# Experts by groups of eight sequences, with plain row stores and a fetch per token

## What was changed

The expert stage now goes through four groups of eight sequences, and within a group through the eight experts, in 32 chunks of 640 places. The split weights of all experts stay on chip (`wh` and `wl` have a place for each). The high part of the gate product is the upper half of its fp32 word, read with a stride of two; only the low part is computed. ScalarE moves the output of a chunk out of PSUM, without the probabilities, and it is stored to memory as it is. The router computes for every token the two row numbers and probabilities, so that the side table and its matmuls go. When all eight experts of a group are stored, GpSimd fetches each token's two rows with an indirect DMA, and VectorE weights and adds them and starts the layernorm, one sequence per chunk of the next group. The places of the one-hot matrix are ordered place by expert instead of expert by place. Two upward buffers of three banks replace the former assignment of banks.

```diff
+    G = 8
+    NG = B // G
+    GS = G * CAP
+    SUB = GS // P
+    NB = NG * E
...
-                    sp.dma_start(slot_rows[:, :, bass.ds(bd * CAP, CAP)].rearrange("e a c -> a e c"),
-                                 rows_out[:, :, :]).then_inc(rows_stored, 16)
...
+            def store_y(nb):
+                g, e = nb // E, nb % E
+                sp.wait_ge(eo_a, nb + 1)
+                r0 = 1 + e * GS
+                sp.dma_start(y_rows[g][r0:r0 + GS, :].rearrange("(s p) c -> p s c", p=P), eo[:, nb % 2, :, :])\
+                    .then_inc(y_stored[nb % 2], 16)
...
+            load_expert(1)
+            sp.wait_ge(x1_stored, 16 * B)
+            load_x1(0)
+            load_x1(1)
+            for nb in range(NB):
+                if 2 <= nb + 2 < E:
+                    load_expert(nb + 2)
+                if nb:
+                    store_y(nb - 1)
+                q = nb - E
+                if q >= 2:
+                    store_out(q - 2)
+                if q >= 1:
+                    load_x1(q + 1)
+            store_y(NB - 1)
+            for q in range(NB - E - 2, B):
+                store_out(q)
+                if q + 3 < B:
+                    load_x1(q + 3)
...
-            def add_rows(nb, c, par, cpar):
-                pool.wait_ge(eo_v, nb + 1)
-                for s in range(SUB):
-                    g.indirect_dma_start(
-                        out=acc, out_offset=bass.IndirectOffsetOnAxis(
-                            ap=idx[:, par, c * SUB + s:c * SUB + s + 1], axis=0),
-                        in_=eo[:, cpar, s, :], in_offset=None, compute_op=ALU.add).then_inc(added[cpar], 16)
...
+            for e in range(1, E):
+                split_weights(e)
...
+            def gather(q):
+                gp = q // G
+                if q % G == 0:
+                    for stored in y_stored:
+                        pool.wait_ge(stored, (gp + 1) * E // 2 * 16)
+                if q >= 2:
+                    pool.wait_ge(cv, n(q - 2, CV, "z1"))
                 pool.sem_inc(passed_p, 1)
+                for k in range(K_TOP):
+                    for h in range(2):
+                        g.indirect_dma_start(
+                            out=yg[:, q % 2, k, h, :], out_offset=None, in_=y_rows[gp],
+                            in_offset=bass.IndirectOffsetOnAxis(ap=idx[:, q, k, h:h + 1], axis=0))\
+                            .then_inc(gathered[q % 2], 16)
...
+            pool.wait_ge(zero_stored, NG * 16)
+            pool.wait_ge(idx_v, 1)
+            gather(0)
+            for q in range(B):
+                if q + 1 < B:
+                    gather(q + 1)
+                rstd_c(q)
...
+                def one_hot():
                     dve.wait_ge(zv, n(bz, ZV, "dpa"))
-                    v.tensor_scalar(dp[:, :, :], dpa[:, :, :], -1.0, None, ALU.add).then_inc(zv, 1)
-                def one_hot():
-                    dve.wait_ge(zv, n(bz, ZV, "dp"))
                     if since(bz, 1):
                         dve.wait_ge(dt, prev(bz, DT, "l1"))
                     for h in range(2):
-                        v.tensor_tensor(onehot[:, h, :, :],
-                                        iota_c[:, :].rearrange("p (o c) -> p o c", o=1).to_broadcast([P, E, CAP]),
-                                        dp[:, h, :].rearrange("p (e o) -> p e o", o=1).to_broadcast([P, E, CAP]),
+                        v.tensor_tensor(onehot[:, h, :, :], iota_c[:, :, :],
+                                        dpa[:, h, :].rearrange("p (o e) -> p o e", o=1).to_broadcast([P, CAP, E]),
                                         ALU.is_equal).then_inc(zv, 1)
-                def slot_info(q):
-                    if isinstance(bd, int) and bd == 0:
-                        dve.wait_ge(setup_p, 3)
-                    dve.wait_ge(dt, n(bd, DT, f"i{q}"))
-                    if since(bd, 1):
-                        dve.wait_ge(rows_stored, bd * 16)
-                    v.tensor_tensor(rows_out[:, 4 * q:4 * q + 4, :],
-                                    p_d[0:NAUX, 0:HALF].rearrange("p (e c) -> p e c", c=CAP),
-                                    aux_mask[0:NAUX, 4 * q:4 * q + 4, :], ALU.mult).then_inc(dv, 1)
...
+            def gate_chunk(nb):
+                p = nb % 2
                 for k in range(FK):
+                    u = nb * FK + k
+                    dve.wait_ge(silu_a, u + 1)
+                    if nb >= 2 and k == 0:
+                        dve.wait_ge(down_t, nb - 1)
                     rows = P if k < 3 else FT
+                    h3 = up[k % 2][:, GS:2 * GS] if k < 3 else up[1][0:FT, 0:GS]
+                    v.tensor_tensor(g32[0:rows, p, k, :], sil[0:rows, k % 2, :], h3, ALU.mult).then_inc(gate_v, 1)
                     if k:
+                        low_part(nb, k - 1)
+            def low_part(nb, k):
+                p, rows = nb % 2, P if k < 3 else FT
+                dve.wait_ge(gate_v, nb * FK + k + 1)
+                low = gl[:, p, k, :] if k < 3 else g_hl[FT:2 * FT, p, k, :, 1]
+                v.tensor_tensor(low, g32[0:rows, p, k, :], g_hl[0:rows, p, k, :, 1], ALU.subtract).then_inc(low_v, 1)
+            def combine(q):
+                p = q % 2
+                dve.wait_ge(gathered[p], (q // 2 + 1) * 4 * 16)
+                dve.wait_ge(x1_loaded[p], (q // 2 + 1) * 16)
+                if q >= NZ:
+                    dve.wait_ge(out_stored[q % NZ], q // NZ * 16)
+                for h in range(2):
+                    ins = v.scalar_tensor_tensor(out=zc[:, q % NZ, h, :], in0=yg[:, p, 0, h, :],
+                                                 scalar=prob[:, q, h, 0:1], in1=x1c[:, p, h, :],
+                                                 op0=ALU.mult, op1=ALU.add)
+                ins.then_inc(cv, 1)
+            def combine_second(q):
+                p = q % 2
+                dve.wait_ge(cv, n(q, CV, "z0"))
+                for h in range(2):
+                    ins = v.scalar_tensor_tensor(out=zc[:, q % NZ, h, :], in0=yg[:, p, 1, h, :],
+                                                 scalar=prob[:, q, h, 1:2], in1=zc[:, q % NZ, h, :],
+                                                 op0=ALU.mult, op1=ALU.add)
+                ins.then_inc(cv, 1)
...
+            for nb in range(NB):
+                q = nb - E - 1
+                if q >= 0:
+                    combine(q)
+                gate_chunk(nb)
+                if q >= 0:
+                    combine_second(q)
+                    statistics_c(q)
+                low_part(nb, FK - 1)
+                if q >= 0:
+                    variance_c(q)
+            for q in range(NB - E - 1, B):
+                combine(q)
+                combine_second(q)
+                statistics_c(q)
+                variance_c(q)
...
+            def chunk(nb):
+                for k in range(FK):
+                    u = nb * FK + k
+                    act.wait_ge(up_t, u + 1)
+                    if u >= 2:
+                        act.wait_ge(gate_v, u - 1)
                     rows = P if k < 3 else FT
+                    h1 = up[k % 2][:, 0:GS] if k < 3 else up[1][FT:P, 0:GS]
                     a.activation(sil[0:rows, k % 2, :], h1, ACT.Silu).then_inc(silu_a, 1)
+            def evacuate(nb):
+                act.wait_ge(down_t, nb + 1)
+                if nb >= 2:
+                    act.wait_ge(y_stored[nb % 2], nb // 2 * 16)
+                a.activation(eo[:, nb % 2, :, :].rearrange("p s m -> p (s m)"), down_ps[:, 0:GS], ACT.Copy)\
+                    .then_inc(eo_a, 1)
...
+            for nb in range(NB):
+                chunk(nb)
+                if nb:
+                    evacuate(nb - 1)
+                if nb >= E + 2:
+                    scale_c(nb - E - 2)
+            evacuate(NB - 1)
+            for q in range(NB - E - 2, B):
+                scale_c(q)
...
-                    m = NAUX if part == "i" else C
-                    src = {"i": aux, "h": x1h, "l": x1l}[part]
+                    src = {"h": x1h, "l": x1l}[part]
                     for h in range(2):
-                        ins = t.matmul(p_d[0:m, 0:HALF], src[:, o, h, :],
-                                       onehot[:, h, 4 * q:4 * q + 4, :].rearrange("p e c -> p (e c)"),
+                        ins = t.matmul(p_d[:, 0:HALF], src[:, o, h, :],
+                                       onehot[:, h, HC * q:HC * (q + 1), :].rearrange("p c e -> p (c e)"),
                                        start=(h == 0), stop=(h == 1))
...
+            def up_half(nb, e, k, part):
+                g = nb // E
+                u = nb * FK + k
+                if u >= 2 and part == 0:
+                    pe.wait_ge(gate_v, u - 1)
+                w0 = (k + 3 * part) * P if k < 3 else 6 * P
+                lo, hi = part * GS, (part + 1) * GS
+                while lo < hi:
+                    end = min(hi, (lo // 512 + 1) * 512)
+                    o_ = up[k % 2][:, lo:end]
+                    s0 = g * GS + lo - part * GS
```

(149 more changed lines are left out.)

486 lines of the change are left out of this document (131 added, 355 removed).

## The computation

```python
x = layernorm(x + attention(x))            # 16 heads, causal, elu + 1 feature maps
w = softmax(x @ gate_w.T)                  # 8 experts, the top 2 are chosen
count = cumsum(one_hot(top2), axis=tokens) # within one sequence
kept = count <= 80                         # capacity of an expert in one sequence
y = sum over kept choices of w[e] * ((silu(x @ w1[e]) * (x @ w3[e])) @ w2[e])   # 128 -> 448 -> 128
out = layernorm(x + y)
```

## Where the time went without the edit

| what | value |
|---|---|
| median of 3 runs | 1083.65 us |
| lowest and highest run | 1081.9 us, 1085.42 us |
| span of the profiled execution | 1075.7 us |
| TensorE busy | 888.2 us (83%) |
| VectorE busy | 827.1 us (77%) |
| GpSimd busy | 832.6 us (77%) |
| ScalarE busy | 660.3 us (61%) |

### One profiled run, no edit

The page is one execution under the profiler, slowest core; times in us unless marked ns, Lnnn a source line. Parts: engine busy times, 40 slices in busy tenths (PEclk is TensorE's granted clock), DMA queues, the critical chain, the costliest instruction groups (busy, mean ns, idle before and its releaser), DMA issues. The chain is left out here.

```text
span 1075.7 us, 31881 instructions
## 1 busy us (share of the span) xinstructions
PE 888.2 (83%) x9024; PEld 571.0 (53%) x9064; DVE 827.1 (77%) x1993; ACT 660.3 (61%) x1506; POOL 832.6 (77%) x928
## 2 busy tenths in 40 slices
PE   4888898988989989899898967997989889898900
PEld 2656565665665656566566632554555546455500
DVE  4599888988898888988888964876868677685625
ACT  4667777777776777767777744554545445454408
POOL 6778788787887888878878752878787787888754
PEclk9997666666676676766767657999989899998955
DMA  0030000000000000000010001334343343423355
GB/s 28 22 99 19 23 27 16 21 26 21 27 16 21 27 21 27 16 21 27 16 32 16 24 13 39 56 31 60 31 63 56 34 58 30 59 26 33 31 117 220
DMA packets 66892, 41.55 MB, mean 39 GB/s; under 512 B 14666, under 2 KB 64588, under 8 KB 66844
## 3 DMA queue, kind: packets, MB, share of 16 engines
q0 software_dynamic: 23040, 10.50, 10.7%
q1 hardware_dynamic: 43804, 30.46, 9.4%
HBM read 19.68 MB, written 21.25 MB: 38 GB/s over the span
## 5 line engine op out<-in xcount | busy, mean ns | idle before, releaser
L619 POOL DMA_INDIRECT acc<-eo,idx x160 | 266.8, 1667 | 82.0 <-issue 67.7
L547 POOL TENSOR_TENSOR am<-am 128x512 bf16<-128x512 f32 x192 | 247.1, 1306 | 74.9 <-ACT am L1131 71.7
L728 DVE TENSOR_TENSOR am<-bank,tri 128x512 f32<-128x512 f32 x256 | 171.3, 681 | 36.2 <-PE bank L1358 33.6
L1220 ACT ACTIVATE sil<-bank 128x512 f32<-128x512 f32 (+1 forms) x160 | 95.2, 595 | 124.0 <-PE bank L1508 118.6
L1131 ACT ACTIVATE am<-am 128x512 bf16<-128x512 f32 x256 | 157.5, 623 | 18.0 <-DVE am L728 15.9
L949 DVE TENSOR_TENSOR am<-sil,bank 128x512 f32<-128x512 f32 (+1 forms) x160 | 108.4, 683 | 41.9 <-ACT sil L1220 41.1
L1358 PE MATMUL bank<-qkT 32*128 32x128 bf16 x1024 | 132.1, 291 | 2.6 <-DVE am L728 1.6
L1212 ACT ACTIVATE gh<-am 128x512 bf16<-128x512 f32 (+1 forms) x160 | 99.7, 623 | 50.0 <-DVE am L949 49.2
L1507 PE MATMUL bank<-xdl,wh 128*128 (+1 forms) x280 | 107.9, 385 | 10.9 <-issue 5.9
L1506 PE MATMUL bank<-xdh,wh 128*128 (+1 forms) x240 | 92.3, 384 | 24.2 <-DVE am L949 24.1
L1376 PE MATMUL bank<-vh,am 128*128 128x9 bf16 x1024 | 101.9, 171 | 7.8 <-DVE s L746 3.6
(11 more groups left out here) (164 smaller groups left out, 2292.2 us busy)
## 6 DMA issues: line engine op xcount, KB each, us to landing
wst<-w SPq DMA_DIRECT2D x24, 192.0 KB
xT<-x_t SPq DMA_DIRECT2D x32, 128.0 KB, 2.1
x<-x SPq DMA_DIRECT2D x32, 128.0 KB, 2.1
acc<-x SPq DMA_DIRECT2D x32, 128.0 KB, 1.8
xdh<-acc SPq DMA_DIRECT2D x8, 512.0 KB, 4.1
out<-xdh SPq DMA_DIRECT2D x8, 512.0 KB, 2.8
acc<-eo,idx POOLq DMA_INDIRECT x160, 3.3
acc<-zrow SPq DMA_DIRECT2D x1, 1280.0 KB, 6.9
```

What stands on the lines that cost most here:

```text
L547: g.tensor_tensor(am_hl[:, 1, r, :, :], am32[:, r, :, :], am_hl[:, 0, r, :, :], ALU.subtract)\
L619: g.indirect_dma_start(out=acc, out_offset=bass.IndirectOffsetOnAxis(ap=idx[:, par, c * SUB + s:c * SUB + s + 1], axis=0), in_=eo[:, cpar, ...
L728: v.tensor_tensor(am32[:, r, :, :], p_sc[r % 2][:, :].rearrange("p (j t) -> p j t", j=J), m, ALU.mult).then_inc(yv, 1)
```

## Measured

Change in run time: +7.0%.

The changed kernel takes 1158.56 us (median of 4 runs, 1157.6 to 1159.72) and the kernel before 1082.78 us in the runs beside it; the ratio is 1.0703, with a 95% interval of 1.0661 to 1.0746. It is 76 us slower.

A forecast was written before the change was run, and what follows sets the result against it. The prediction took the attention slots as bound by VectorE and TensorE together. Its terms, minus 40, minus 31, plus 36 and plus 26 us, sum to minus 9 us, 1075 us; likeliest was 1070 us, range 1015 to 1125 us.

The forecast's parts named there:

- The slots: In each of 33 attention slots, work taken off VectorE and TensorE saves 1.2 us: minus 40 us.
- The forecast's way to a slower result: Expert chunks gain nothing, slots bound by TensorE's clock give back only 0.4 us each: about 1132 us; slower overall 0.37.
- The chunks: In the expert stage, 32 chunks of 640 at 10.4 us each take 333 us for 364: minus 31 us.
- The boundaries: At three group boundaries VectorE waits about 12 us for fetched rows ahead of the next gates: plus 36 us.
- The end: After the last group, eight remaining sequences with fetches and inverse root make the stage 82 us for 56: plus 26 us.

## Afterwards

### Why the prediction was wrong

The forecast was 1070 us, faster; measured were 1158.6 us for 1082.8, slower by 76 us. Its sum had four terms: minus 40 us in the 33 slots, minus 31 us in the chunks of the expert stage, plus 36 us at the group boundaries, plus 26 us after the last group.

**The slots: the step that failed.** The forecast read the slots as bound by VectorE and TensorE together, since both were busy for 87% of them, and so turned work taken off these engines into time. Measured, the slots became 71 us longer (657.1 to 728.1 us), while VectorE's busy time in 300 us fell from 261 to 210. The work did go: a one-hot write took 487 ns for 1179. The Trainium skill, "Vector Engine (DVE) Microarchitecture Reference", section 5.1 on the performance modes, has a two-source operation on two-byte operands run at the base rate where one element is read again and again, and two elements at a time where a whole row is; the trace agrees with a step of that kind. The shortest of these writes took 811 ns before and 479 ns after. But in the changed kernel no busy engine set the slot's length: the order of the instructions did.

**The main cause is the new place of the dispatch steps.** The side table's matmuls were taken out and the four dispatch steps moved up into their places and the next ones, each of them behind the eviction of the step before, which stands in ScalarE's program behind work for other sequences. TensorE, which goes through its program in order, stood 25.2 us in 12 slots at the dispatches, 2.1 us in each; the slot grew from 19.1 to 21.85 us. With the four steps and their evictions back at their old places, and all else as changed, the kernel took 1094.8 us: 64 of the 76 us. Two single waits make up most of it: with only the eviction of the second step moved ahead of the router's exponential, 1136.8 us (22 us less); with the fourth step also put back behind the projections, 1109.6 us (27 us less again). The last 15 us, which answer in size to a wait of 0.5 us a slot at the second step, were not taken away by themselves. And with the old places and only the first of these waits put into TensorE's program, 22 us were lost again. The Trainium skill, "PSUM — Partial Sum Buffer", section "Engine vs sequencer instructions", calls the queues of ScalarE, VectorE and GpSimd strict FIFO and has matmuls start and complete in program order; these waits are what that means here. The forecast did not speak of the move at all, and the description of the change does not either: it priced the operations that come and go, and not the new order of those that stay.

**The clock is at most a small part of it.** The granted clock in the slots fell from 0.66 to 0.52, close to the lower of its two levels (1.2 of 2.4 GHz), which looks like a cause. But at a granted clock of 0.50 in both, a slot took 19.8 us before the change and 21.85 us after it, so that 2.05 of the 2.7 us stand without any difference in clock. And in one execution of the kernel with the eviction moved and the fourth step put back, slots took 20.35 us each at 0.50 and at 0.67 alike. With the new places and four matmuls added to each slot, a slot took 21.2 us where the clock was 0.66 and 21.85 us where it was 0.50; whether the clock or the slot led there is open, and that kernel took 1154.2 us in its one run. The forecast's way to a slower result (slots bound by TensorE's clock, chunks gaining nothing, 1132 us) had the right sign and not the mechanism: the chunks did gain, and most of what the slots lost stands at an equal clock.

**Even with the old places the slots gave nothing back.** With the dispatch steps put back the slots ended at 666.9 us, 10 us later than before, with slots of 19.7 us for 19.1, though VectorE was busy 234 us of 300 for 261. The forecast's 40 us would not have come with any order that was tried. In the chain of waits of that kernel stands the new product of row numbers, 1.1 us on VectorE ahead of the next sequence's features, where before a step of 0.42 us stood, and TensorE stands longer at the transposes that need these features, 2.3 us in a slot for 1.5. That this accounts for the 10 us was read, not tested.

**The chunks: right.** A steady chunk of 640 took 10.0 us where 10.4 were forecast, and TensorE was busy for 63.9 of 65 us in it: VectorE, forecast to come level with it, was busy for 53.3. **The boundaries: right, a little over.** VectorE stood 29 us in all for the first fetched rows of three groups, 11 us at the longest, and the chunk there took 20 to 21 us, 32 us more in all, for 36 forecast. With a first chunk whose output left PSUM 24.8 us after the start of the stage instead of 16.0, the expert stage came out at 366 us for 365: what larger chunks gave, the boundaries and the start took back.

**The end: mis-sized.** The stage after the last group grew by 10 us and not by 26. The forecast priced a fetch at the 1.67 us of the scatter-add; it took 1.04 us on GpSimd over the whole run, and an inverse root of two columns 0.73 us in the last stage where the old one of eight took 1.64. That these two make up the whole difference was not tested.

Taken together the three terms outside the slots were forecast at plus 31 us and came to plus 11; the slots were forecast at minus 40 and came to plus 71 of the 82 us between the two profiles.

### What to carry to other kernels

In a software pipeline where each engine runs its program in order, busy shares of 87% on two engines do not say that the work on them sets the period: ask what the next slot waits for, and whether the period holds at another clock, with the clock read from the spacing of matmuls and not from the granted figure alone. When a change frees a place in such a program, do not move a step into it without looking what its producer stands behind on the producer's own engine; putting the steps back is a cheap test and here was worth 64 us. A fetch that is released by the last store of a group needs other work between that store and its first use, or the in-order engine that uses it stops for the whole round trip.

### What the runs showed of the hardware

In one kernel (the second eviction moved ahead, the fourth dispatch step put back) the slot took 20.35 us both at a granted clock of 0.50 and at 0.67. The granted clock is not always TensorE's pace: from 60 to 160 us of the changed kernel with four matmuls added to each slot it reads 1.00, and matmuls of 384 columns start 0.27 to 0.32 us apart, as they do at 0.50, while at a 1.00 in the kernel with the dispatch steps put back they start 0.16 to 0.17 us apart. An indirect DMA that fetches 128 rows of 512 bytes held GpSimd for 1.04 us on average, one that adds them to memory for 1.67 us. The small product of row numbers, 32 elements on each partition, took 1.09 us on VectorE where its neighbours of 16 elements took 0.18 us. In the kernel with the dispatch steps put back, in the 30 sequences in which GpSimd was in a product of 128x512 elements when it began, it ended 0.04 to 0.06 us after that product; in the last two, with GpSimd idle, it took 0.19 us. So a GpSimd operation under way seems to have held it; no run takes that operation away.
